# A shifted-window attention block with a mixture of four experts: a new order of the turn on every engine

## The chip, the cores and the metric

The kernel runs on one core of a Trainium2 chip. The metric is the time of one execution on the device in microseconds (us), lower is better. Times of the kernel before: three runs, median 4895.53 us, 4894.38 to 4896.74.

## The reference, cut to what matters

```python
x = x + conv(_ln_c(x), w_qkv, pos_emb, w_out, b_out)       # x: (16, 56, 56, 96)
t = tokens(x)
t = t + ffn(_ln_t(t), gate_w, gate_b, w1, b1, w2, b2)

def conv(x, ...):       # 7 x 7 windows, 12 heads of 32, image rolled by 3 rows and columns
    q, k, v = split(roll(x) @ w_qkv.T)
    dots = q @ k.T * scale + pos_emb[rel] + shift_mask
    out = softmax(dots) @ v
    return roll_back(out @ w_out.T + b_out)

def ffn(x, ...):        # 4 experts, the 2 best of each token by a softmax gate
    masked = normalised(top_2(softmax(x @ gate_w + gate_b)))
    h = gelu(x @ w1[e] + b1[e])                            # exact gelu, 96 -> 384
    return sum(masked[e] * (h[e] @ w2[e] + b2[e]) for e in range(4))
```

## The kernel before

The 16 images are cut into 128 strips of 7 rows. A strip is 8 windows of 7 x 7, 392 tokens, in four tiles of up to 112 rows. Each engine has its own program, a function `turn(d)`, run for d from -2 to 126; the middle ones (0 to 123) are a loop, the others are unrolled. In one turn four strips are in work at different stages: the down-projections of strip d, the out-projection, norm, gate and up-projections of strip d + 1, attention of strip d + 2, and the keys, queries and values of strip d + 3. The order within a turn is written out by hand in each engine's `turn`, and every engine does its steps strictly in that order, each behind its semaphore waits.

TensorE (PE) has these steps. `out_project` (L453) makes y. `ffn_down` (L479), four times, one per expert, writes bank 3 of PSUM. `scores` (L417), for four pairs of windows, write the two banks ps_s, which DVE's `logits` must have read before the next pair. `turn_probs` (L428) transposes the probabilities of a pair, `attend` (L444) multiplies them with the values. `first_norm` (T1) and `second_norm` (T2), both L387, transpose the normalised strip for the projections. `project` (k0 to k2, q0 to q2) and `ffn_up` (up0 to up11) are `product` (L380): three fp16 matmuls of 392 columns, high and low halves. `values` (L402) make v0 to v3. `gate_scores` is L380 too.

ScalarE (ACT) copies results out of PSUM (L616: xT, k, q, vd, probT, yb, tT), takes the exponentials of the softmax (L641, in place in prob) and the gelus (L672). VectorE (DVE) does the residual (L818), `norm_stats` and `centre` (L743 to L752), `normalise` (L760, for xhat and for that), the low halves of the fp16 pairs (L833), `logits` (L776 two reads of PSUM, L783 row maximum, L785 subtraction), `probabilities` (L793 row sum, L795 reciprocal, L797 multiply), `outputs_copy` (L808) and the gate's small operations (L825 to L872). GpSimd (POOL) makes the inverse roots (`root`, L993 and L995), the residual with its bias (`residual_copy`, xb, L998) and `combine`, three operations per expert (biased L1004, weighted L1010, acc L1014). SyncE (SP) issues the loads, the stores and the spread of the keys (k to kd, L306).

The two lists FRONT and TAIL give the order in which results take turns in the PSUM banks: FRONT alternates between banks 0 and 1, TAIL goes round banks 2 to 5, which it shares with attention (bank 2 its outputs, 4 and 5 the transposed probabilities) and with the down-projections (bank 3).

What `that` needs before PE can transpose it: y, then on DVE residual, statistics and `centre`, on POOL `root`, on DVE `normalise`:

```python
def second_norm(u, s):
    pe.wait_ge(that_done, s + 1)
    transpose_tiles(u, "T2", that, ident)
```

Of the kernel before, what the change touches and what calls it, by code (L numbers as in the profile page):

```python
# [65 lines left out]
FRONT_BANKS, TAIL_BANKS = (0, 1), (2, 3, 4, 5)  # L66
BANK_O, BANK_H, BANK_PT = 2, 3, (4, 5)
FRONT_UPS = 4
VALUES = [f"v{n}" for n in range(PAIRS)]
UPS = [f"up{n}" for n in range(UP)]  # L70
PREP = ["T1", "k0", "k1", "k2", "q0", "q1", "q2"] + VALUES
FRONT = ["y", "T2", "T1", "gate", "k0", "k1", "k2", "q0", "q1", "q2"] + UPS[:FRONT_UPS]
TAIL = VALUES + UPS[FRONT_UPS:]
FRONT_LAST = ["y", "T2", "gate"] + UPS[:FRONT_UPS]
FIRST_TURN = -2
assert len(FRONT) % 2 == 0 and len(TAIL) % 4 == 0 and len(UPS[FRONT_UPS:]) % 4 == 0
# [7 lines left out]
class Uses:  # L84
# [4 lines left out]
    def __init__(self, turn, back=0):  # L89
        self.front, self.tail = FRONT, TAIL  # L90
        self.turn = turn
        if not isinstance(turn, int):
            self.before = lambda per_turn, start: turn * per_turn + (1 - back) * per_turn + start
            self.odd = 0
            return
        turn = turn - back
        started = 0
        if turn <= FIRST_TURN:
            self.front, self.tail = PREP, []
            started = 0 if turn < FIRST_TURN else len(PREP)  # L100
        elif turn >= STRIPS - 3:
            self.front, self.tail = FRONT_LAST, UPS[FRONT_UPS:]
# [6 lines left out]
        self.tail_started = (max(full, 0) * len(TAIL) + last * len(UPS[FRONT_UPS:])) // 4  # L109
        self.before = None  # L110
# [22 lines left out]
def metaformer_block(nc, x, wqkvT, pos, masks, woT, b_out, gate_w, gate_b, w1, b1, w2, b2, eye, rolled, mirror, tri,  # L133
                     out):
    ctx = ExitStack()
    with ctx:
# [215 lines left out]
        def _(pe):  # L352
# [163 lines left out]
            keys(u, range(CHUNKS))  # L516
            queries(u, range(CHUNKS))
            for n in range(PAIRS):
                values(u, n)
# [3 lines left out]
            for p in range(2):  # L523
                scores(u, 0, p)

            def turn(d):
# [7 lines left out]
                if up:  # L534
                    out_project(u, d + 1)
                down(0)
                if attended:
                    scores(made, d + 2, 2)
                    turn_probs(made, d + 2, 0)
                down(1)  # L540
                if attended:
                    attend(made, d + 2, 0)
                    turn_probs(made, d + 2, 1)
                if up:
# [6 lines left out]
                if attended:  # L551
                    attend(made, d + 2, 1)
                if up:
                    gate_scores(u)
                if attended:
                    turn_probs(made, d + 2, 2)
                if prepared:
                    keys(u, (0, 1))
                if attended:
                    attend(made, d + 2, 2)  # L560
                if prepared:
                    keys(u, (2,))
                    queries(u, (0,))
# [3 lines left out]
                if prepared:  # L567
                    queries(u, (1, 2))
                if attended:
                    attend(made, d + 2, 3)  # L570
                if up:
                    ffn_up(u, (0,))
                if prepared:
                    scores(u, d + 3, 0)
                for n in range(PAIRS):
# [8 lines left out]
                if up:  # L584
                    ffn_up(u, range((FRONT_UPS + UP) // 2, UP))
# [14 lines left out]
        def _(act):  # L600
# [29 lines left out]
            def values_copy(u, n):  # L630
                ps = full(u, f"v{n}")
                for odd in range(2):
# [45 lines left out]
            chunk_copies(u, "k", k, range(CHUNKS))  # L678
            chunk_copies(u, "q", q, range(CHUNKS))
            for n in range(PAIRS):  # L680
                values_copy(u, n)
            act.wait_ge(halved, 2)

            def turn(d):
# [7 lines left out]
                if attended:  # L692
                    exponentials(d + 2, 0)
                    exponentials(d + 2, 1)
                down(0)
                if attended:
                    probT_copy(d + 2, 0)
                down(1)
                if attended:
                    probT_copy(d + 2, 1)  # L700
                if up:
                    tT_copy(u)
                if attended:
                    exponentials(d + 2, 2)
                if prepared:
                    xT_copy(u)
# [3 lines left out]
                if prepared:  # L710
                    chunk_copies(u, "k", k, (0, 1))
                if up:
                    gate_exponentials(u, d + 1)
                if attended:
                    exponentials(d + 2, 3)
                if prepared:
                    chunk_copies(u, "k", k, (2,))
                    chunk_copies(u, "q", q, (0,))
# [3 lines left out]
                if prepared:  # L722
                    chunk_copies(u, "q", q, (1, 2))
                if up:
                    gelus(u, (0,))
                for n in range(PAIRS):
                    if up and n + 1 < FRONT_UPS:
                        gelus(u, (n + 1,))
                    if prepared:
                        values_copy(u, n)  # L730
                if up:
                    gelus(u, range(FRONT_UPS, UP))
# [7 lines left out]
        def _(dve):  # L740
# [198 lines left out]
            for p in range(2):  # L939
                logits(0, p)  # L940

            def turn(d):
# [4 lines left out]
                if attended:  # L947
                    probabilities(d + 2, 0)
                if up:
                    norm_stats(x1, st2, mv2, stats2, mean2, d + 1)  # L950
                    centre(that, x1, mv2, mean2, centred2, d + 1)
                if attended:
                    probabilities(d + 2, 1)
                if up:
                    normalise(that, rs2, rstd2, centred2, that_done, d + 1)
                if attended:
                    logits(d + 2, 2)
                    outputs_copy(d + 2, 0)
                if up:
                    tT_low(u, d + 1)  # L960
                if prepared:
                    xT_low(u, d + 3)
                if attended:
                    probabilities(d + 2, 2)
                    outputs_copy(d + 2, 1)
                if up:
                    gate_logits(u, d + 1)
                if attended:
                    logits(d + 2, 3)
                    probabilities(d + 2, 3)  # L970
                    outputs_copy(d + 2, 2)
                    outputs_copy(d + 2, 3)
                if prepared:
                    logits(d + 3, 0)
                if up:
                    gate_weights(d + 1)
                if valid(d + 4):
                    dve.wait_ge(x_loaded, (d + 5) * 4 * 16)
                    norm_stats(x_in, st1, mv1, stats1, mean1, d + 4)
                    centre(xhat, x_in, mv1, mean1, centred1, d + 4)  # L980
                if prepared:
                    logits(d + 3, 1)
                if valid(d + 4):
                    normalise(xhat, rs1, rstd1, centred1, xhat_done, d + 4)
# [5 lines left out]
        def _(pool):  # L990
# [42 lines left out]
            def turn(d):  # L1033
                if valid(d + 1):
                    root(mv2, ve2, rs2, 1, mean2, var2, rstd2, d + 1)
                    copied(pool, Uses(d), "y")
                if valid(d + 2):
                    pool.wait_ge(xr_loaded, (d + 3) * 4 * 16)
                    residual_copy(d + 2)
                if valid(d):  # L1040
                    for e in range(E):
                        combine(d, e)
                if valid(d + 4):
                    root(mv1, ve1, rs1, 0, mean1, var1, rstd1, d + 4)
                if valid(d + 1):
# [56 lines left out]
```

## Time and profile before

| | |
|---|---|
| median of three runs | 4895.53 us |
| profiled execution | 4898.15 us |
| its span on the core | 4896.4 us |
| PE busy | 4780.1 us (98%) |
| DVE busy | 3612.3 us (74%) |
| ACT busy | 3009.0 us (61%) |
| POOL busy | 2273.3 us (46%) |
| granted clock of PE | 0.999 of full speed |

The profiled execution is one more run, with its own time; the span goes from the first to the last instruction that the profiler recorded. A busy share says how much of the span an engine had an instruction in work, not whether it could have been fed faster: matmuls are pipelined, and the end of each is modelled. In a timeline a row is one or several instructions of a kind (x12), with the time of the first one's start and the time from there to the end of the last one. The difference between the starts of two rows of one engine is what the first of them costs that engine.

### The profile page before, as it was taken

What the parts mean: (1) busy time and instruction counts of PE and PEld (TensorE: products, weight loads), DVE (VectorE), ACT (ScalarE), POOL (GpSimd) and SP (SyncE); (2) the same over time, 40 slices, a digit from 0 to 9 for tenths busy, and PEclk for the clock granted to TensorE, in tenths of its full rate; (3) what the DMA queues carried; (4) which work ended last, traced back from release to release, by engine and by line L of the source; (5) the groups of instructions that cost most, each with busy time, mean ns of one, the idle gap of its engine ahead of it and who ended that gap; (6) DMA issues with size and microseconds to landing.
All of it is one profiled execution on the core that took longest, in us unless ns stands there. A gap on an engine that the chain in (4) does not pass through costs nothing.

```text
span 4896.4 us, 143648 instructions
## 1 busy us (share of the span) xinstructions
PE 4780.1 (98%) x52484; PEld 3694.7 (75%) x52484; DVE 3612.3 (74%) x9383; ACT 3009.0 (61%) x6016; POOL 2273.3 (46%) x2444
## 2 busy tenths in 40 slices
PE   6999999999999999999999999999999999999998
PEld 4777777777777777777777777777777777777776
DVE  7777777777777777777777777777777777777775
ACT  3666666666666666666666666666666666666665
POOL 2444444444444444444444444544454445444544
PEclk9999999999999999999999999999999999999999
DMA  1111111111111111111111111111111111111110
GB/s 45 27 31 27 27 26 32 27 27 26 32 27 27 26 32 26 28 26 32 26 28 26 32 26 27 27 32 26 27 27 32 26 27 27 31 26 27 27 31 13
DMA packets 233620, 137.59 MB, mean 28 GB/s; under 512 B 183595, under 2 KB 233499, under 8 KB 233596
## 3 DMA queue, kind: packets, MB, share of 16 engines
q1 hardware_dynamic: 230744, 135.68, 11.7%
q10 hardware_dynamic: 2852, 1.58, 0.1%
q8 instruction: 16, 0.26, 0.0%
q14 instruction: 8, 0.07, 0.0%
HBM read 40.80 MB, written 19.27 MB: 12 GB/s over the span
## 4 chain that ended last, share of the span: by engine, by line
PE 66%; ACT 13%; DVE 7%; DMA 6%; SPq 4%; issue 4%; DVEq 0%; ACTq 0%; POOL 0%; POOLq 0%
PE mm L479 20%; PE mm L380 13%; PE ps_s L417 12%; ACT vd L616 9%; DMA kd<-k 6%; PE mm L453 6%; PE mm L444 5%; PE mm L428 5%; SPq L306 4%; ACT hT L672 3%; PE mm L387 3%; DVE prob L785 2%; DVE prob L776 2%; DVE rowmax L783 2%; PE mm L402 2%
## 5 line engine op out<-in xcount | busy, mean ns | idle before, releaser
L479 PE MATMUL mm<-w2s,hT 128*112 128x96 f32 x12288 | 1298.2, 262 | 3.0 <-ACT yb L616 2.9
L479 PEld LDWEIGHTS mm<-w2s,hT 128*112 128x112 f32 x12288 | 1258.1, 178 | 48.2 <-issue 39.6
L993 POOL TENSOR_TENSOR ve<-mv,eps 112x4 f32<-112x4 f32 x256 | 146.4, 572 | 1997.2 <-DVE mv L747 1997.1
L672 ACT ACTIVATE hT<-mm,drop 128x392 f32<-128x392 f32 x1536 | 825.9, 588 | 200.1 <-PE mm L380 189.1
L1004 POOL TENSOR_TENSOR biased<-yb,b2s 112x384 f32<-112x384 f32 x512 | 550.6, 1075 | 505.1 <-ACT yb L616 505.1
L616 ACT ACTIVATE yb<-mm 112x384 f32<-112x384 f32 x512 | 251.6, 491 | 832.0 <-PE mm L479 832.0
L616 ACT ACTIVATE probT<-mm 128x392 f32<-128x392 f32 (+1 forms) x1024 | 369.5, 413 | 612.1 <-PE mm L428 612.1
L776 DVE SCALAR_TENSOR_TENSOR prob<-ps_s,score_scale,bias 128x392 f32<-128x392 f32 (+1 forms) x1024 | 488.2, 518 | 315.0 <-PE ps_s L417 308.1
L417 PE MATMUL ps_s<-kd,q 128*64 128x196 f32 x6144 | 625.8, 337 | 22.5 <-DMA kd<-k 11.2
L1014 POOL TENSOR_TENSOR acc<-acc,weighted 112x384 f32<-112x384 f32 x512 | 626.5, 1224 | 40.1
L380 PE MATMUL mm<-tT_high,w_high 97*128 97x392 f16 x1536 | 517.2, 337 | 44.0 <-ACT vd L616 42.3
L417 PEld LDWEIGHTS ps_s<-kd,q 128*64 128x64 f32 x6144 | 395.6, 135 | 181.8 <-issue 107.7
L808 DVE COPY oT<-mm 128x294 f32<-128x294 f32 (+1 forms) x512 | 227.5, 444 | 380.2 <-PE mm L444 380.2
L380 PE MATMUL mm<-tT_low,w_high 97*128 97x392 f16 x1536 | 506.4, 330 | 0.0
L380 PE MATMUL mm<-tT_high,w_low 97*128 97x392 f16 x1536 | 506.4, 330 | 0.0
L616 ACT ACTIVATE vd<-mm 64x384 f32<-64x384 f32 x1024 | 493.6, 482 | 17.0 <-PE mm L402 3.7
L444 PEld LDWEIGHTS mm<-probT,vd 128*64 128x64 f32 x12288 | 401.2, 138 | 111.7 <-ACT probT L616 84.0
L793 DVE TENSOR_REDUCE rowsum<-prob 128x12 f32<-128x588 f32 x512 | 389.2, 760 | 116.6 <-ACT prob L641 99.5
L444 PE MATMUL mm<-probT,vd 128*64 128x49 f32 x12288 | 465.4, 225 | 3.9 <-ACT probT L616 2.5
L641 ACT ACTIVATE prob<-prob 128x588 f32<-128x588 f32 x512 | 346.2, 701 | 186.1 <-DVE prob L785 184.7
L428 PE MATMUL mm<-ident,prob 128*128 128x128 f32 x3072 | 446.7, 282 | 10.5 <-DVE prob L797 10.5
L1010 POOL TENSOR_TENSOR weighted<-biased,gate 112x384 f32<-112x384 f32 x512 | 428.4, 837 | 48.5
(126 smaller groups left out, 8327.9 us busy)
## 6 DMA issues: line engine op xcount, KB each, us to landing
kd<-k SPq DMA_DIRECT2D x512, 147.0 KB, 2.9
x_in<-in_x SPq DMA_DIRECT2D x384, 42.0 KB
xr<-in_x SPq DMA_DIRECT2D x384, 42.0 KB
out<-acc SPq DMA_DIRECT2D x384, 42.0 KB
x_in<-in_x SPq DMA_DIRECT2D x128, 21.0 KB
xr<-in_x SPq DMA_DIRECT2D x128, 21.0 KB
out<-acc SPq DMA_DIRECT2D x128, 21.0 KB
w1s<-in_w ACTq DMA_DIRECT2D x1, 576.0 KB
```

The costliest lines, as they stand in the source:

```text
L380: ins = nc.tensor.matmul(out, weights(w), inputs(x), start=start and n == 0, stop=stop and n == 2)
L417: ins = nc.tensor.matmul(o, q[:, c, w * N:w * N + SLOT], kd[:, c, :, w * N:w * N + N], start=True, stop=True)
L428: ins = nc.tensor.transpose(ps_pt[h // 4][:, (h % 4) * 128:(h % 4 + 1) * 128], prob[p][:, 2 * h:2 * h + 2, :], ident[:, :])
L444: ins = nc.tensor.matmul(o[r, h // 2, w2, :, :], vd[:, 2 * p + w2, h, :], probT[p % 2][:, h, w2, :], start=True, stop=True)
L479: ins = nc.tensor.matmul(ps_h[0:TP, t * C:(t + 1) * C], hT[:, e * EC + j, t * TP:(t + 1) * TP], w2s[:, e * EC + j, :], start=(j == 0), sto ...
L616: return nc.scalar.activation(dst, src, ACT.Copy)
L672: done(u, f"up{n}", nc.scalar.activation(hT[:, n, 0:T], ps[:, 0:T], ACT.Gelu, scale=drop[:, 1:2]))
L776: ins = nc.vector.scalar_tensor_tensor(b[:, 2 * HC * bank:2 * HC * bank + heads, 0:N], ps_s[bank][:, 0:heads * N].rearrange("p (h j) -> p ...
L793: nc.vector.tensor_reduce(rowsum[:, :], b[:, :, 0:N], AX.X, ALU.add).then_inc(sum_done, 1)
L1004: nc.gpsimd.tensor_tensor(biased[:, :, :], yb[e % 2][:, :, :], b2s[:, e:e + 1, :].broadcast_to([TP, TILES, C]), ALU.add).then_inc(biased_d ...
L1010: nc.gpsimd.tensor_tensor(weighted[:, :, :], biased[:, :, :], gate[:, :, e:e + 1].broadcast_to([TP, TILES, C]), ALU.mult).then_inc(weighte ...
L1014: nc.gpsimd.tensor_tensor(acc[:, :, :], acc[:, :, :], weighted[:, :, :], ALU.add).then_inc(acc_done, 1)
```

## The change

The steps of all engines stay the same; their order within a turn is another, and so is the sharing of PSUM banks. On PE, T1 goes to the front of the turn, behind y. Scores 2 of the next strip are made at the end of the turn with scores 0 and 1 (three of four), where before two were; scores 3 stands ahead of the second down-projection. Keys, queries and the four values stand between the steps of attention; the up-projections, all but the first, stand in groups of two or three with the scores between them. T2 goes behind attend 1. All twelve up-projections are in TAIL, on banks 3, 4, 5 and 2 in turn, and the values are in FRONT. ACT, DVE and POOL follow: POOL combines expert 0 ahead of the root, and its copy of the residual stands behind the second combine. The shapes of all products are as they were. A wait is new on ACT: a values copy waits until the attention of the strip before has read its pair.

```diff
-FRONT_BANKS, TAIL_BANKS = (0, 1), (2, 3, 4, 5)
+FRONT_BANKS, TAIL_BANKS = (0, 1), (3, 4, 5, 2)
...
-FRONT = ["y", "T2", "T1", "gate", "k0", "k1", "k2", "q0", "q1", "q2"] + UPS[:FRONT_UPS]
-TAIL = VALUES + UPS[FRONT_UPS:]
+FRONT = ["y", "T1", "k0", "k1", "k2", "q0", "T2", "v0", "q1", "q2", "gate", "v1", "v2", "v3"]
+TAIL = UPS
...
                 if up:
                     out_project(u, d + 1)
+                if prepared:
+                    first_norm(u, d + 3)
                 down(0)
                 if attended:
-                    scores(made, d + 2, 2)
+                    scores(made, d + 2, 3)
+                down(1)
+                if attended:
                     turn_probs(made, d + 2, 0)
-                down(1)
+                if prepared:
+                    keys(u, (0, 1))
                 if attended:
                     attend(made, d + 2, 0)
                     turn_probs(made, d + 2, 1)
-                if up:
-                    second_norm(u, d + 1)
-                if prepared:
-                    first_norm(u, d + 3)
-                if attended:
-                    scores(made, d + 2, 3)
-                down(2)
...
                 if prepared:
                     keys(u, (2,))
                     queries(u, (0,))
+                if attended:
+                    attend(made, d + 2, 1)
+                if up:
+                    second_norm(u, d + 1)
+                if prepared:
+                    values(u, 0)
+                down(2)
+                if attended:
+                    turn_probs(made, d + 2, 2)
...
-                for n in range(PAIRS):
-                    if up and n + 1 < FRONT_UPS:
-                        ffn_up(u, (n + 1,))
-                    if prepared:
-                        values(u, n)
-                if up:
-                    ffn_up(u, range(FRONT_UPS, (FRONT_UPS + UP) // 2))
-                if prepared:
-                    scores(u, d + 3, 1)
-                if up:
-                    ffn_up(u, range((FRONT_UPS + UP) // 2, UP))
+                if prepared:
+                    values(u, 3)
+                for p, ns in enumerate(((1, 2), (3, 4, 5), (6, 7, 8), (9, 10, 11))):
+                    if up:
+                        ffn_up(u, ns)
+                    if prepared and p < 3:
+                        scores(u, d + 3, p)
...
-            def values_copy(u, n):
+            def values_copy(u, n, s):
                 ps = full(u, f"v{n}")
+                if not first(s):
+                    act.wait_ge(heads_done, (s - 1) * PAIRS + n + 1)
...
             def turn(d):
+                if valid(d):
+                    combine(d, 0)
                 if valid(d + 1):
                     root(mv2, ve2, rs2, 1, mean2, var2, rstd2, d + 1)
                     copied(pool, Uses(d), "y")
+                if valid(d):
+                    combine(d, 1)
                 if valid(d + 2):
                     pool.wait_ge(xr_loaded, (d + 3) * 4 * 16)
                     residual_copy(d + 2)
                 if valid(d):
-                    for e in range(E):
-                        combine(d, e)
+                    combine(d, 2)
                 if valid(d + 4):
                     root(mv1, ve1, rs1, 0, mean1, var1, rstd1, d + 4)
+                if valid(d):
+                    combine(d, 3)
```

How the order moves on three engines, in the loop's turn. Rows between those shown are left out where a line of dots stands. The changed kernel's line numbers lie 6 higher on DVE and POOL from the logits on, and 2 higher on ACT.

On DVE, from the residual to the second copy of attention's output, before. `that<-that,rs` is the normalisation that T2 waits for, `prob<-prob,rowinv` ends the probabilities of a pair.

```order
L818 TENSOR_TENSOR x<-mm,xb 112x384
...
L797 TENSOR_TENSOR prob<-prob,rowinv 128x12x49
...
L752 TENSOR_TENSOR that<-x,mv 112x384
...
L797 TENSOR_TENSOR prob<-prob,rowinv 128x12x49
L760 TENSOR_TENSOR that<-that,rs 112x384
...
L785 TENSOR_TENSOR prob<-prob,rowmax 128x12x49
L808 COPY oT<-mm 128x3x7x14
```

The same stretch of DVE now:

```order
L824 TENSOR_TENSOR x<-mm,xb 112x384
...
L803 TENSOR_TENSOR prob<-prob,rowinv 128x12x49
...
L839 TENSOR_TENSOR xT_low<-mm,xT_high 96x392
...
L803 TENSOR_TENSOR prob<-prob,rowinv 128x12x49
...
L758 TENSOR_TENSOR that<-x,mv 112x384
...
L791 TENSOR_TENSOR prob<-prob,rowmax 128x12x49
L814 COPY oT<-mm 128x3x7x14
...
L803 TENSOR_TENSOR prob<-prob,rowinv 128x12x49
L766 TENSOR_TENSOR that<-that,rs 112x384
```

Between the centring (L752, L758) and the normalisation of `that` stood one pair's probabilities; now there stand a whole logits step, a copy and one pair's probabilities, and the low half of xT has moved ahead of the centring.

On POOL, the start of the turn before:

```order
L993 TENSOR_TENSOR ve<-mv,eps 112x4
L995 TENSOR_TENSOR rs<-ve,minus_half 112x4
L998 TENSOR_TENSOR xb<-xr,bos 112x384
L1004 TENSOR_TENSOR biased<-yb,b2s 112x384
L1010 TENSOR_TENSOR weighted<-biased,gate 112x384
L1014 TENSOR_TENSOR acc<-acc,weighted 112x384
```

And now:

```order
L1010 TENSOR_TENSOR biased<-yb,b2s 112x384
L1016 TENSOR_TENSOR weighted<-biased,gate 112x384
L1020 TENSOR_TENSOR acc<-acc,weighted 112x384
L999 TENSOR_TENSOR ve<-mv,eps 112x4
L1001 TENSOR_TENSOR rs<-ve,minus_half 112x4
L1010 TENSOR_TENSOR biased<-yb,b2s 112x384
L1016 TENSOR_TENSOR weighted<-biased,gate 112x384
L1020 TENSOR_TENSOR acc<-acc,weighted 112x384
L1004 TENSOR_TENSOR xb<-xr,bos 112x384
```

Three wide operations stand ahead of the root that the normalisation of `that` needs, and three more ahead of xb.

On ACT, the gelu phase before (vd is the copy of values, two instructions for each of four):

```order
L672 ACTIVATE hT<-mm,drop 128x392 x2
...
L616 ACTIVATE vd<-mm 64x12x32 x2
...
L672 ACTIVATE hT<-mm,drop 128x392
L616 ACTIVATE vd<-mm 64x12x32 x2
L672 ACTIVATE hT<-mm,drop 128x392
L616 ACTIVATE vd<-mm 64x12x32 x4
...
L672 ACTIVATE hT<-mm,drop 128x392 x4
```

And now:

```order
L616 ACTIVATE vd<-mm 64x12x32 x2
L674 ACT_TABLE_LOAD
L674 ACTIVATE hT<-mm,drop 128x392
L616 ACTIVATE vd<-mm 64x12x32 x2
L674 ACTIVATE hT<-mm,drop 128x392 x3
...
L674 ACTIVATE hT<-mm,drop 128x392 x4
```

One values copy is left between the gelus.

## Rows read from the trace of the kernel before

**Rows 1.** The page: busy time of each engine and its share of the span.

```profile
PE 4780.1 (98%) x52484; PEld 3694.7 (75%) x52484; DVE 3612.3 (74%) x9383; ACT 3009.0 (61%) x6016; POOL 2273.3 (46%) x2444
```

**Rows 2.** Timeline of PE, one turn: start us, us, line, output<-inputs, [idle before].

```profile
2408.12 2.51 PE L453 MATMUL mm<-wo,oT 128*112 128x96 f32 x24
...
2418.76 0.64 PE L387 MATMUL mm<-ident,that 112*96 112x112 f32 x4
2419.33 0.67 PE L387 MATMUL mm<-rolls,xhat 112*96 112x112 f32 x4
2419.93 1.22 PE L417 MATMUL ps_s<-kd,q 128*64 128x196 f32 x12
...
2425.77 0.33 PE L380 MATMUL mm<-xT_high,wqkv_high 96*128 96x392 f16 x1
...
2426.27 0.33 PE L380 MATMUL mm<-xT_high,wqkv_high 96*128 96x392 f16 x1
...
2426.86 0.91 PE L444 MATMUL mm<-probT,vd 128*64 128x49 f32 x24
...
2433.78 0.34 PE L380 MATMUL mm<-tT_high,w_high 97*128 97x392 f16 x1
...
2434.59 1.22 PE L417 MATMUL ps_s<-kd,q 128*64 128x196 f32 x12
...
2440.41 0.33 PE L380 MATMUL mm<-tT_high,w_high 97*128 97x392 f16 x1
...
2442.08 0.34 PE L380 MATMUL mm<-tT_high,w_high 97*128 97x392 f16 x1 [0.34 <-ACT vd L616]
...
2445.83 0.35 PE L453 MATMUL mm<-wo,oT 128*112 128x96 f32 x2
```

**Rows 3.** Timeline of DVE in the same turn.

```profile
2408.72 0.55 DVE L760 TENSOR_TENSOR xhat<-xhat,rs 112x384 f32<-112x384 f32 x1
2410.84 0.56 DVE L818 TENSOR_TENSOR x<-mm,xb 112x384 f32<-112x384 f32 x1 [1.58 <-PE mm L453]
2411.54 0.77 DVE L793 TENSOR_REDUCE rowsum<-prob 128x12 f32<-128x588 f32 x1
...
2413.29 0.73 DVE L743 BATCH_NORM_STATS2 st<-x 112x6 f32<-112x96 f32 x4
...
2415.01 0.76 DVE L793 TENSOR_REDUCE rowsum<-prob 128x12 f32<-128x588 f32 x1
...
2416.75 1.35 DVE L760 TENSOR_TENSOR that<-that,rs 112x384 f32<-112x384 f32 x1
2418.03 0.94 DVE L776 SCALAR_TENSOR_TENSOR prob<-ps_s,score_scale,bias 128x392 f32<-128x392 f32 x2
...
2419.81 0.77 DVE L785 TENSOR_TENSOR prob<-prob,rowmax 128x588 f32<-128x588 f32 x1
2420.50 0.46 DVE L808 COPY oT<-mm 128x294 f32<-128x294 f32 x1
2420.87 0.55 DVE L833 TENSOR_TENSOR tT_low<-mm,tT_high 96x392 f16<-96x392 f32 x1
...
2427.49 0.98 DVE L785 TENSOR_TENSOR prob<-prob,rowmax 128x588 f32<-128x588 f32 x1
```

**Rows 4.** Timeline of ACT in the same turn.

```profile
2413.03 0.49 ACT L616 ACTIVATE yb<-mm 112x384 f32<-112x384 f32 x1 [1.52 <-PE mm L479]
```

**Rows 5.** Timeline of POOL in the same turn.

```profile
2415.23 1.01 POOL L995 TENSOR_TENSOR rs<-ve,minus_half 112x4 f32<-112x4 f32 x1
2416.21 1.49 POOL L998 TENSOR_TENSOR xb<-xr,bos 112x384 f32<-112x384 f32 x1
2417.66 1.31 POOL L1004 TENSOR_TENSOR biased<-yb,b2s 112x384 f32<-112x384 f32 x1
...
2425.93 0.83 POOL L1010 TENSOR_TENSOR weighted<-biased,gate 112x384 f32<-112x384 f32 x1
2426.84 1.00 POOL L1014 TENSOR_TENSOR acc<-acc,weighted 112x384 f32<-112x384 f32 x1
```

More of the change, by code:

```diff
@@ L108, in __init__ @@
         self.started = started // 2
-        self.tail_started = (max(full, 0) * len(TAIL) + last * len(UPS[FRONT_UPS:])) // 4
+        self.tail_started = (max(full, 0) + last) * len(TAIL) // 4
         self.before = None
@@ L515, in _ @@
             pe.wait_ge(halved, 1)
-            keys(u, range(CHUNKS))
-            queries(u, range(CHUNKS))
-            for n in range(PAIRS):
+            keys(u, (0, 1, 2))
+            queries(u, (0,))
+            values(u, 0)
+            queries(u, (1, 2))
+            for n in range(1, PAIRS):
                 values(u, n)
@@ L522, in _ @@
             pe.wait_ge(halved, 2)
-            for p in range(2):
+            for p in range(3):
                 scores(u, 0, p)
@@ L677, in _ @@
             xT_copy(u)
[L678 to L681, printed above, removed]
+            chunk_copies(u, "k", k, (0, 1, 2))
+            chunk_copies(u, "q", q, (0,))
+            values_copy(u, 0, 0)
+            chunk_copies(u, "q", q, (1, 2))
+            for n in range(1, PAIRS):
+                values_copy(u, n, 0)
             act.wait_ge(halved, 2)
@@ L722, in turn @@
                 if prepared:
-                    chunk_copies(u, "q", q, (1, 2))
+                    values_copy(u, 2, d + 3)
                 if up:
                     gelus(u, (0,))
-                for n in range(PAIRS):
-                    if up and n + 1 < FRONT_UPS:
-                        gelus(u, (n + 1,))
-                    if prepared:
-                        values_copy(u, n)
+                if prepared:
+                    values_copy(u, 3, d + 3)
                 if up:
-                    gelus(u, range(FRONT_UPS, UP))
+                    gelus(u, range(1, UP))
             turns(act, turn)
@@ L938, in _ @@
             dve.wait_ge(bias_built, 1)
-            for p in range(2):
+            for p in range(3):
                 logits(0, p)
@@ L948, in turn @@
                     probabilities(d + 2, 0)
+                if prepared:
+                    xT_low(u, d + 3)
+                if attended:
+                    probabilities(d + 2, 1)
                 if up:
@@ L952, in turn @@
                 if attended:
-                    probabilities(d + 2, 1)
+                    logits(d + 2, 3)
+                    outputs_copy(d + 2, 0)
+                    probabilities(d + 2, 2)
                 if up:
@@ L980, in turn @@
                     centre(xhat, x_in, mv1, mean1, centred1, d + 4)
+                if attended:
+                    outputs_copy(d + 2, 2)
+                if up:
+                    gate_logits(u, d + 1)
+                    gate_weights(d + 1)
+                if attended:
+                    outputs_copy(d + 2, 3)
+                if prepared:
+                    logits(d + 3, 0)
+                if valid(d + 4):
+                    normalise(xhat, rs1, rstd1, centred1, xhat_done, d + 4)
                 if prepared:
                     logits(d + 3, 1)
-                if valid(d + 4):
-                    normalise(xhat, rs1, rstd1, centred1, xhat_done, d + 4)
+                    logits(d + 3, 2)
             turns(dve, turn)
```

70 lines of the change are left out of this document (27 added, 43 removed).

## The prediction

> **What bounds the kernel now.** The page's first table comes first: TensorE (PE) is busy for 98% of the span, the others for 74% and less [rows 1]. A busy PE need not be PE at its peak, so next comes PE's timeline over one turn of the loop, which is where a step's true price is read, from its start to the start of the next one. The reader is to see that one turn lasts 37.71 us (2408.12 to 2445.83), and that its steps follow each other almost without a gap [rows 2]. The exception is the gelu phase. Two up-projections in a row cost 1.67 us there (2440.41 to 2442.08), and the row says why: PE waits for ACT's copies of the values, L616. Two that wait for nothing cost 2 × 0.50 (2425.77 to 2426.27 for one) [rows 2]. That is 0.67 us lost. The first up-projection takes 0.81 us to the scores behind it (2433.78 to 2434.59), where a projection ahead of an fp32 step takes 0.59 (2426.27 to 2426.86), so 0.22 more is lost [rows 2]. PE's own work in a turn is therefore 37.71 - 0.89 = 36.82 us. The third view is the timeline of DVE and POOL. Each is off the bound today, and what counts is where they touch each other, below.
>
> **What the change takes out.** PE's steps stay the same in number and shape, so its 36.82 us stay. Of the four values copies on ACT, which stood between the gelus, one is left there; the other three stand beside down-projections and attention, where ACT now waits for PE. The 0.89 us of waits go: -0.89 × 125 full turns = -111 us. What hides the third logits in the gelu phase is the spacing of PE's steps. From the end of scores 0 to the start of scores 2 PE has two groups of three up-projections (0.50 + 0.50 + 0.59 each) and scores 1 (12 matmuls, 1.22 with the overlap at their end), some 4.3 us [rows 2]. In it DVE does logits 0 (2.47 us, 2418.03 to 2420.50), the normalisation of xhat (0.55) and the two PSUM reads of logits 1: about 1.0, since the reads and a row maximum take 1.78 together (2418.03 to 2419.81) and the maximum covers as many elements as the subtraction of 0.77 behind it, an estimate [rows 3]. That is 4.0 us and some tenths of waking up. It fits, narrowly, and I cost it at nothing, with 0.3 us as its upper bound. SP's keys move (the spread of kd) come about 10 us earlier against the scores that need them, though behind the loads of xr, so they cost nothing either.
>
> **What comes late instead.** The transpose of "that" (T2) needs the chain residual, norm statistics, root on POOL, normalisation, and on the strictly ordered DVE also everything that stands ahead of it. Count from the start of the out-projection y (2408.12).
>
> PE would reach T2 as follows. In the old order y, down, scores, turn, down, attend, turn take 10.64 us (2408.12 to 2418.76). The new order puts the same seven ahead of T2, plus the transposes of xhat (T1, 0.60, 2419.33 to 2419.93), two pairs of key and query projections (2 × 1.09, 2425.77 to 2426.86) and one more attend (0.91 less the 0.07 by which a step overlaps the next, as T1's 0.67 does: 0.84) [rows 2]. So PE is at T2 at 10.64 + 0.60 + 2.18 + 0.84 = 14.26 us.
>
> DVE starts its residual at 2.72 (2410.84), and that costs 0.70. Its prices by start to start: probabilities 1.75 (2411.54 to 2413.29), statistics and centring 1.72 (to 2415.01), logits 2.47, a copy of attention's output 0.37 (2420.50 to 2420.87), the low half of xT 0.47 (0.55 less the 0.08 by which operations overlap), the last multiply 0.55 [rows 3]. In the new order this gives 3.42, 5.17, 5.64 (probabilities 1), 7.39, 9.11 (logits 3), 11.58, then a wait of 0.17 for attend 0, 12.12 (probabilities 2), 13.87 and "that" at 14.42. With nothing in its way T2 is 0.2 us late, no more.
>
> But POOL gets in its way. The rows show an exclusive use of something by the two engines. DVE's multiply L760 takes 0.55 us on xhat and 1.35 us on "that" (2416.75 to 2418.10); there POOL runs xb from 2416.21 for 1.49 us. The subtraction L785 takes 0.77 alone (2419.81) and 0.98 when POOL's acc (2426.84 to 2427.84) overlaps it [rows 3, 5]. So a two-input DVE operation on SBUF that arrives during a wide POOL operation ends 0.63 us (588 elements) or 0.41 us (384 elements) after POOL's has ended. A wide POOL operation that arrives during such a DVE operation ends about 0.86 us after it: xb ends at 2417.70, 0.86 after the multiply of probabilities 1 (which ends 0.08 after the start of L760 at 2416.75). I take reads of PSUM and row reductions as not held: L776 takes its 0.94 from 2418.03 on while POOL has biased in work (2417.66, for 1.31) [rows 3, 5].
>
> In the old order POOL first makes the root and xb and starts to combine at 2417.66 [rows 5], when "that" is all but done. The new order starts combine 0 as soon as yb is there. The down copy starts 4.91 after y in the old order (2413.03) and 0.60 later in the new one, behind T1: 5.51, plus 0.49 [rows 4], so combine 0 starts at 6.1. From then on POOL is hardly free until T2. Biased, weighted and acc cost about 1.00, 0.83 and 1.00, a root 1.01 [rows 5], with 0.08 between. Laid out by hand, DVE meets it five times:
>
> 1. the multiply of probabilities 1, due 6.70, meets biased (to 7.08) and ends at 7.71, 0.24 late;
> 2. the centring, due 8.87, meets acc (to 9.49) and ends at 9.90, 0.47 more;
> 3. the subtraction of logits 3, due 11.60, meets biased of combine 1 (to 12.02; the root is between) and ends at 12.65, 0.28 more;
> 4. the multiply of probabilities 2, due 14.00, meets acc (to 14.43) and ends at 15.06, 0.29 more;
> 5. the last multiply, due 14.98, meets xb, which took its turn first as in the old order, ran to 15.92, and it ends at 16.33: 0.80 more.
>
> These are 2.08 us, and 0.17 of them fills the wait for attend 0. T2 starts at about 16.4 instead of 14.26. Attend 1 is itself held some tenths, since ACT now has the last exponential in front of its probT; that wait ends before T2's input is there, so it is not added. PE has nothing else to do: it takes its steps in order. A turn then costs 36.82 + (16.4 - 14.26) = 38.96 us, 1.25 more than now. The wait of 2.14 us is bounded from below by 0.2, no meeting at all, and from above by 2.84: a held operation runs its own full length after the release, 0.14 more for each of the five than the rows show. I take the middle value since it is laid out with the very lengths of [rows 3, 5].
>
> The Trainium skill, in "SBUF — State Buffer", section "SBUF: two separate sides", calls this an exclusive lock, held for the whole instruction by whichever of the two starts first, while the other fully blocks. The rows agree that one waits for the other, but a held operation ends earlier than its own full length after the release: 0.41 for 0.55, 0.63 for 0.77, 0.86 for 1.00. Read to the letter, with the full length after each release, the Trainium skill's rule makes the sum 88 us higher, 5135; the rows decide.
>
> **Sum.** 125 full turns × 1.25 = +156 us. Turn -1 has neither down-projections nor combines: by the same layout its T2 comes at 14.4, and it loses two whole downs behind it. The last turns have no keys and values to make. I take -5 us for these edges, between -10 and +3, an estimate. Against the profiled execution, 4898.15 us, that is 5049; it lies 2.6 above the median of the runs, so I predict 5047 us.
>
> **Rivals.**
> - A, the other side, faster: the meetings do not happen (POOL slips into DVE's gaps, or its first combine starts after the centring). T2 then waits 0.2, a turn costs 37.02, the time is 4895.5 - 86 - 5 = 4805. It decides where DVE loses less than about 0.8 us to POOL: then the 0.89 won outweighs it. For it speaks that the chain has just enough room without POOL; against it, that POOL has some 8 wide operations between 6.1 and 16 and DVE five of the two-input kind. 13%.
> - B: only the meetings with xb and with one acc occur, 1.1 us: T2 at 15.4, a turn of 37.96, 4922. 11%.
> - C: more than the forecast. Every held operation costs 0.14 more (0.7 us a turn, 5135), or scores 2 waits for logits 1 as well (0.3 us a turn, 5085). The first of the two is what the rule of the Trainium skill gives to the letter; the chance rests on the rows, where three held operations in three ended sooner. 10%.
> - D: the change does not do what it says, the waits of the gelu phase stay because logits and not values copies now hold the banks: with the contention on top 5047 + 50 to 111. 2%.
> - Forecast, four or five meetings of about the size above: 5000 to 5080. 64%.
>
> The range 4915 to 5120 takes in the forecast, B and the lower part of C; A and the far end stay out. The likeliest case's own range is 5000 to 5080. A measurement here can tell about 0.2%, 10 us. Faster by over that: A and a small part of B, 0.16. Same: 0.02. Slower: 0.82.
>
> **What would show it.** Right: in the timeline of PE, T2 is preceded by an idle time of 1.3 to 1.7 us released by DVE "that", attend 1 by one of some tenths, and the up-projections show none. "That" L766 starts about 15 us after y and takes 1.2 to 1.4 us; the centring of x1 takes about 1.0 instead of 0.56; a turn lasts 38.9. The waits from the values copies leave the list. Wrong: T2 follows attend 1 directly and DVE's two-input operations keep 0.77 and 0.55 (rival A), or idle time appears at scores 1 and 2.

## The result, and the profile after

| | before | after |
|---|---|---|
| median | 4895.48 us (4 runs) | 5228.18 us (4 runs, 5222.35 to 5232.09) |
| ratio of after to before | | 1.068, 95% interval 1.066 to 1.070 |
| span of the profiled execution | 4896.4 us | 5230.3 us |
| granted clock of PE, mean | 0.999 | 0.964 |
| turn of the loop | 37.7 us | 40.6 us in 102 of 125 full turns (41.9 in the first of them), 39.0 in 23 |

The change is slower, as forecast, but by 333 us and not by 151, and the time lies above the range. The page of the profile after, first the row that answers to [rows 1], then the chain of work that ended last:

```profile
PE 4920.8 (94%) x52484; PEld 3869.0 (74%) x52484; DVE 3712.7 (71%) x9383; ACT 2997.8 (57%) x6016; POOL 2164.1 (41%) x2444
...
PE 65%; DVE 25%; issue 9%; DVEq 1%; POOL 0%; ACT 0%; POOLq 0%
```

PE is busy for 140 us more than before with the same 52484 matmuls. Waiting would lower its share and leave its busy time alone; more busy time for the same work means that some of the work ran slower. DVE holds a quarter of the last chain.

PE's timeline of the changed kernel, the turn that starts at 2405.52, and from 2568.04 on a turn of the rarer kind, 39.0 us (start us, us, line, output<-inputs, what ended the idle time before it). It answers to [rows 2]:

```profile
2405.52 2.51 PE L452 MATMUL mm<-wo,oT 128*112 128x96 f32 x24
...
2419.61 0.91 PE L443 MATMUL mm<-probT,vd 128*64 128x49 f32 x24 [0.53 <-ACT probT L616]
2422.00 0.67 PE L386 MATMUL mm<-ident,that 112*96 112x112 f32 x4 [1.49 <-DVE that L766]
...
2423.43 3.97 PE L478 MATMUL mm<-w2s,hT 128*112 128x96 f32 x24
2427.23 0.82 PE L427 MATMUL mm<-ident,prob 128*128 128x128 f32 x6
...
2446.12 0.74 PE L452 MATMUL mm<-wo,oT 128*112 128x96 f32 x6
...
2568.04 0.64 PE L452 MATMUL mm<-wo,oT 128*112 128x96 f32 x5
...
2584.51 0.67 PE L386 MATMUL mm<-ident,that 112*96 112x112 f32 x4 [1.49 <-DVE that L766]
...
2585.73 2.60 PE L478 MATMUL mm<-w2s,hT 128*112 128x96 f32 x24
2588.17 0.82 PE L427 MATMUL mm<-ident,prob 128*128 128x128 f32 x6
...
2607.06 0.64 PE L452 MATMUL mm<-wo,oT 128*112 128x96 f32 x5
```

T2 starts 16.48 us after y in the first turn and 16.47 in the second, behind 0.53 us of idle time ahead of attend 1 and 1.49 ahead of T2 itself. The second turn takes 39.02 us, the first 40.60. Most of the difference of 1.58 stands in one step: the 24 matmuls of the third down-projection take 3.80 us (2423.43 to 2427.23) where they take 2.44 in the other turn (2585.73 to 2588.17). Another 0.21 stands just ahead of it, from T2 on (1.43 against 1.22). Nothing is waited for in either. The windows view of the same stretches (us, busy time of each engine, then PEclk, the granted clock) says what is slower:

```profile
core 0: us, PE busy (x) PEld busy (x) DVE busy (x) ACT busy (x) POOL busy (x), PEclk, DMA share, GB/s
2405.52:2420.45 14.93, 14.39 (x161) 12.25 (x160) 13.06 (x28) 9.02 (x18) 8.36 (x9) 1.00 0.00 0
2420.45:2422.00 1.55, 0.06 (x3) 0.01 (x1) 1.55 (x3) 0.00 (x0) 1.00 (x1) 1.00 0.00 0
2422.00:2423.50 1.50, 1.50 (x17) 1.01 (x17) 1.43 (x4) 0.49 (x1) 0.00 (x0) 0.81 0.24 57
2423.50:2427.40 3.90, 3.90 (x27) 3.90 (x27) 2.59 (x12) 0.97 (x2) 0.00 (x0) 0.63 0.59 138
...
2584.50:2590.00 5.50, 5.49 (x54) 4.52 (x56) 4.04 (x15) 2.93 (x7) 0.99 (x1) 1.00 0.50 116
```

PE's clock is at full, 2.4 GHz, up to T2 and falls to 1.2 GHz behind it (a mean of 0.81 and 0.63 in stretches of which a part is at half), although PE has not a gap left there. The mean of 0.964 over the span amounts to (1 - 0.964) / 0.5 × 5230 = 377 us at the lower level. The Trainium skill says in "TensorE: Matmul & The Clock Gate", Part 1, that the low clock is the default and that activity releases it; by that, idle time of PE can cost more than itself. The rows agree: 1.36 us more for the third down-projection, behind the gap.

DVE, where it meets POOL in the same turn (timelines, as in [rows 3] and [rows 5]):

```profile
2412.21 1.05 DVE L803 TENSOR_TENSOR prob<-prob,rowinv 128x588 f32<-128x588 f32 x1
...
2414.42 1.03 DVE L758 TENSOR_TENSOR that<-x,mv 112x384 f32<-112x384 f32 x1
...
2417.15 1.06 DVE L791 TENSOR_TENSOR prob<-prob,rowmax 128x588 f32<-128x588 f32 x1
...
2419.55 1.05 DVE L803 TENSOR_TENSOR prob<-prob,rowinv 128x588 f32<-128x588 f32 x1
2420.53 1.34 DVE L766 TENSOR_TENSOR that<-that,rs 112x384 f32<-112x384 f32 x1
```

```profile
2411.64 1.00 POOL L1010 TENSOR_TENSOR biased<-yb,b2s 112x384 f32<-112x384 f32 x1 [10.80 <-ACT yb L616]
...
2414.04 1.00 POOL L1020 TENSOR_TENSOR acc<-acc,weighted 112x384 f32<-112x384 f32 x1
...
2416.58 1.00 POOL L1010 TENSOR_TENSOR biased<-yb,b2s 112x384 f32<-112x384 f32 x1
...
2418.98 0.99 POOL L1020 TENSOR_TENSOR acc<-acc,weighted 112x384 f32<-112x384 f32 x1
2419.93 1.52 POOL L1004 TENSOR_TENSOR xb<-xr,bos 112x384 f32<-112x384 f32 x1
```

Each of the five begins inside a POOL operation and ends 0.62 to 0.63 us (588 elements) or 0.41 to 0.42 us (384) behind that one's end. From y on they end at 7.74, 9.93, 12.69, 15.08 and 16.35 us; the prediction had 7.71, 9.90, 12.65, 15.06 and 16.33.

### The profile page after: what moved, and what is told of

It reads as the page before. It is cut to its first block, busy times and chain, and to the rows that moved or that the text cites. A ratio compares the mean times of both kernels' runs of the same rounds, so it can differ in the third digit from the quotient of the medians.

```text
span 5230.3 us, 144156 instructions
## 1 busy us (share of the span) xinstructions
PE 4920.8 (94%) x52484; PEld 3869.0 (74%) x52484; DVE 3712.7 (71%) x9383; ACT 2997.8 (57%) x6016; POOL 2164.1 (41%) x2444
## 3 DMA queue, kind: packets, MB, share of 16 engines
q10 hardware_dynamic: 2852, 1.58, 0.1%
## 4 chain that ended last, share of the span: by engine, by line
PE 65%; DVE 25%; issue 9%; DVEq 1%; POOL 0%; ACT 0%; POOLq 0%
PE mm L379 20%; PE mm L478 16%; PE ps_s L416 8%; PE mm L401 6%; PE mm L452 6%; DVE rowsum L799 5%; PE mm L443 4%; DVE that L766 3%; PE mm L427 3%; DVE prob L803 3%; DVE prob L782 2%; DVE rowmax L789 2%; DVE rowinv L801 2%; PE mm L386 2%; DVE st L749 2%
## 5 line engine op out<-in xcount | busy, mean ns | idle before, releaser
L1010 POOL TENSOR_TENSOR biased<-yb,b2s 112x384 f32<-112x384 f32 x512 | 511.3, 999 | 2444.2 <-ACT yb L616 2444.2
L478 PE MATMUL mm<-w2s,hT 128*112 128x96 f32 x12288 | 1488.5, 284 | 2.8 <-ACT yb L616 2.7
L478 PEld LDWEIGHTS mm<-w2s,hT 128*112 128x112 f32 x12288 | 1403.0, 196 | 87.0 <-issue 48.2
L674 ACT ACTIVATE hT<-mm,drop 128x392 f32<-128x392 f32 x1536 | 811.5, 587 | 298.5 <-PE mm L379 293.8
L1016 POOL TENSOR_TENSOR weighted<-biased,gate 112x384 f32<-112x384 f32 x512 | 521.7, 1019 | 48.5
L1020 POOL TENSOR_TENSOR acc<-acc,weighted 112x384 f32<-112x384 f32 x512 | 510.2, 996 | 40.2
L803 DVE TENSOR_TENSOR prob<-prob,rowinv 128x588 f32<-128x588 f32 x512 | 466.5, 911 | 17.7
L791 DVE TENSOR_TENSOR prob<-prob,rowmax 128x588 f32<-128x588 f32 x512 | 433.0, 846 | 17.4
L427 PE MATMUL mm<-ident,prob 128*128 128x128 f32 x3072 | 430.7, 277 | 2.9 <-DVE prob L803 2.9
```

Source lines behind the costliest of these rows:

```text
L427: ins = nc.tensor.transpose(ps_pt[h // 4][:, (h % 4) * 128:(h % 4 + 1) * 128], prob[p][:, 2 * h:2 * h + 2, :], ident[:, :])
L478: ins = nc.tensor.matmul(ps_h[0:TP, t * C:(t + 1) * C], hT[:, e * EC + j, t * TP:(t + 1) * TP], w2s[:, e * EC + j, :], start=(j == 0), sto ...
L674: done(u, f"up{n}", nc.scalar.activation(hT[:, n, 0:T], ps[:, 0:T], ACT.Gelu, scale=drop[:, 1:2]))
L803: nc.vector.tensor_tensor(b[:, :, 0:N], b[:, :, 0:N], rowinv.rearrange("p (h o) -> p h o", o=1).broadcast_to([128, HEADS, N]), ALU.mult).t ...
L1010: nc.gpsimd.tensor_tensor(biased[:, :, :], yb[e % 2][:, :, :], b2s[:, e:e + 1, :].broadcast_to([TP, TILES, C]), ALU.add).then_inc(biased_d ...
L1016: nc.gpsimd.tensor_tensor(weighted[:, :, :], biased[:, :, :], gate[:, :, e:e + 1].broadcast_to([TP, TILES, C]), ALU.mult).then_inc(weighte ...
```

## The experiments

Each kernel is compared with runs of the kernel before on the same chip. All but one start from the changed kernel; the run with POOL's new order in the kernel before starts from that. Turns and idle times are those of each kernel's profiled execution.

**The idle time filled: nine matmuls.** The matmuls write to the bank that T2 then overwrites.

```diff
             def second_norm(u, s):
+                ps = take(u, "T2")
+                for n in range(9):
+                    nc.tensor.matmul(ps[:, 0:T], wqkv_hl[0][:, 0:128], xT[0][:, 0:T], start=True, stop=True)
                 pe.wait_ge(that_done, s + 1)
```

> The changed kernel, with nine extra fp16 matmuls of 392 columns (0.166 us each, 1.5 us) issued between attend 1 and T2's wait, into the bank that T2 overwrites; everything else as it is. Theory (the wait ahead of T2 costs itself, 2.1 us a turn, and behind it PE's clock falls to half in 102 of 125 turns, 1.61 us each time): T2 still starts 16.5 us after y, the granted clock stays at full, nearly every turn takes 39.0 us, 5060 to 5070 us in all. Rival (the 1.6 us behind T2 are something else, such as a late input or a busy bank): the turns stay at 40.6, 5228 us, or rise by what the extra matmuls take.

Measured: 5056.93 us, ratio 1.033 (1.031 to 1.035), granted clock 0.999, all full turns 38.94 to 38.97 us, T2 at 16.42. A kernel with more work is 171 us faster, 3 us below the range expected. The clock theory holds, and the rival is out.

**Four matmuls.** The same edit with range(4).

> The same with four extra matmuls (0.67 us), so that some 0.9 us of the wait ahead of T2 stays idle, beside the 0.5 us ahead of attend 1. Clock theory: fewer turns at half clock than the 102 of the changed kernel, the time between 5065 and 5228 us. If idle time counts by its sum only, some turns stay at 40.6. Rival (another cause): 5228.

Measured: 5057.91 us, ratio 1.034 (1.032 to 1.035), no full turn above 38.97. PE's timeline:

```profile
2419.24 0.91 PE L443 MATMUL mm<-probT,vd 128*64 128x49 f32 x24 [0.51 <-ACT probT L619]
2420.08 0.84 PE L490 MATMUL mm<-xT_high,wqkv_high 96*128 96x392 f16 x4
2421.57 0.68 PE L386 MATMUL mm<-ident,that 112*96 112x112 f32 x4 [0.66 <-DVE that L769]
```

0.66 us ahead of T2 and 0.51 ahead of attend 1 are still idle, and the clock does not fall. The expectation of a time between the two was too cautious.

**The same four matmuls where PE is not idle**, ahead of values 0.

```diff
                 ps = take(u, f"v{n}")
+                if n == 0:
+                    for _ in range(4):
+                        nc.tensor.matmul(ps[:, 0:T], wqkv_hl[0][:, 0:128], xT[0][:, 0:T], start=True, stop=True)
```

> The changed kernel with the same four extra matmuls as in the run of four, but behind T2, ahead of values 0, where PE is not waiting: the idle time ahead of T2 stays 1.5 us whole. Clock theory (it is the idle stretch that lets the clock fall): most turns still fall to half clock, and the time rises by the extra matmuls' 0.67 us a turn, 84 us, and a little for those that run at half clock: 5290 to 5330 us. Rival (the mere extra work keeps the clock up): the slow turns vanish, 5140 to 5150 us.

Measured: 5406.26 us, ratio 1.104 (1.103 to 1.106), granted clock 0.949. 28 of the 125 full turns take 39.8 us, the other 97 take 41.4 or 43.0. So extra work as such does not keep the clock up; of the two places tried, only the one in the gap does. The size was off, 76 us above the range expected: that counted on low clock of the old length. In the turns of 43 us nearly all of the third down-projection and the work around it run at 1.2 GHz:

```profile
2631.60:2640.00 8.40, 8.36 (x51) 7.22 (x52) 4.07 (x15) 1.95 (x4) 0.31 (x1) 0.59 0.37 90
```

That window of 8.4 us, which starts with T2, has a mean of 0.59. Why the low clock lasts longer with this placing is open; no run separates the causes.

**POOL waits for that.**

```diff
-                if valid(d):
-                    combine(d, 0)
                 if valid(d + 1):
                     root(mv2, ve2, rs2, 1, mean2, var2, rstd2, d + 1)
                     copied(pool, Uses(d), "y")
+                    pool.wait_ge(that_done, d + 2)
                 if valid(d):
+                    combine(d, 0)
                     combine(d, 1)
                 if valid(d + 2):
```

> The changed kernel with another order on POOL: root first, then a wait until that is normalised, then combine 0, combine 1, xb, combine 2, root, combine 3. Contention theory (the five meetings of DVE's two-input operations with POOL's wide ones make T2 late): that is done 14.4 to 14.6 us after y, T2 waits at most 0.4 us, no half clock, a turn of 37.0 to 37.3 us, 4805 to 4850 us in all, faster than both kernels. Rival 1 (DVE's new order is too long by itself): T2 stays near 16 us after y, above 5000 us. Rival 2 (POOL's work, pushed back by 8 us, now holds something later, the gate's last operation or the store): a new wait at the end of the turn, 4850 to 5000 us.

Measured: 4930.52 us, ratio 1.007 (1.006 to 1.009). T2 starts 14.60 us after y with 0.20 us of idle time, granted clock 0.998: the first half came as expected, and rival 1 is out. The turns took 37.8 or 38.1 us (one 38.6), though. That is in the range of rival 2 and of its kind, as POOL's late work holds something, but neither the gate nor the store. PE's timeline shows the new wait, and SP's what is behind it:

```profile
2405.57 1.22 PE L416 MATMUL ps_s<-kd,q 128*64 128x196 f32 x12 [0.57 <-DMA kd<-k]
```

```profile
2398.37 2.11 SPq L309 DMA_DIRECT2D xr<-in_x  x4
2400.62 2.57 SPq L305 DMA_DIRECT2D kd<-k  x4
```

SP issues the spread of the keys behind the load of xr, and that waits until POOL has made xb, now late in the turn: xb starts 21.2 us after y here and 14.4 in the changed kernel. Scores 0, the first of the next strip, wait for the keys.

**xb first.** POOL's turn begins with the wait for y's reader and with xb, then come root, the wait for that, combine 0, 1, 2, root, combine 3.

```diff
-                if valid(d):
-                    combine(d, 0)
                 if valid(d + 1):
-                    root(mv2, ve2, rs2, 1, mean2, var2, rstd2, d + 1)
                     copied(pool, Uses(d), "y")
-                if valid(d):
-                    combine(d, 1)
                 if valid(d + 2):
                     pool.wait_ge(xr_loaded, (d + 3) * 4 * 16)
                     residual_copy(d + 2)
+                if valid(d + 1):
+                    root(mv2, ve2, rs2, 1, mean2, var2, rstd2, d + 1)
+                    pool.wait_ge(that_done, d + 2)
                 if valid(d):
+                    combine(d, 0)
+                    combine(d, 1)
                     combine(d, 2)
```

> As the run with POOL waiting for that, but xb made first in POOL's turn, as soon as the residual has read the old one, so that SP can load xr and spread the keys early; then root, the wait for that, combine 0, 1, 2, root, combine 3. Theory (the 0.67 us that the first scores waited for kd in that run come from SP's queue, where the spread stands behind the load of xr, which waits for xb): the wait is gone, T2 still waits 0.3 us, a turn of 37.1 to 37.3 us, 4815 to 4840 us. Rival (the late keys have another cause, or xb early meets DVE's multiply of probabilities 0 and costs as much): 4880 us or more.

Measured: 4839.80 us, ratio 0.989 (0.987 to 0.991), turns of 37.24 to 37.28 but for the first, 37.07. On SP the spread now starts 13.7 us after y instead of 24.7 (the turns start at 2348.04 here and at 2375.93 there):

```profile
2361.77 2.57 SPq L305 DMA_DIRECT2D kd<-k  x4
```

The wait for kd is gone, and the kernel is 1.1% faster than the kernel before.

**Combine made narrow.** Every operation of combine has 4 columns of one tile instead of 384 over four tiles. The first of the three:

```diff
-                nc.gpsimd.tensor_tensor(biased[:, :, :], yb[e % 2][:, :, :],
-                                        b2s[:, e:e + 1, :].broadcast_to([TP, TILES, C]),
+                nc.gpsimd.tensor_tensor(biased[:, 0, 0:4], yb[e % 2][:, 0, 0:4],
+                                        b2s[:, e, 0:4],
                                         ALU.add).then_inc(biased_done, 1)
...
```

> The changed kernel with combine's three operations cut to one tile and four columns, in the same order; it leaves out the bias, the gate's weight and the sum of the experts for all other columns. xb stays as wide as it was. Contention theory: no meeting is left but the one with xb, which now comes before that is due; T2 waits at most 0.5 us, a turn of 37.0 to 37.3, 4800 to 4850 us. Rival (order of DVE and not contention): T2 near 16 us after y, above 5000 us.

Measured: 4818.51 us, ratio 0.984 (0.982 to 0.986), full turns of 37.13 or 37.14 us (the first 37.07), T2 14.60 after y with 0.20 us of idle time, none ahead of attend 1. The order on DVE and PE is that of the change. DVE's timeline has the held operations at their own lengths again:

```profile
2341.04 0.77 DVE L803 TENSOR_TENSOR prob<-prob,rowinv 128x588 f32<-128x588 f32 x1
...
2342.96 0.56 DVE L758 TENSOR_TENSOR that<-x,mv 112x384 f32<-112x384 f32 x1
...
2348.26 0.55 DVE L766 TENSOR_TENSOR that<-that,rs 112x384 f32<-112x384 f32 x1
```

0.77, 0.56 and 0.55 stand for 1.05, 1.03 and 1.34. So the contention with combine's operations, and not the length of DVE's new order, makes T2 late.

**that ahead of the probabilities of pair 2 on DVE**, POOL as changed.

```diff
                     outputs_copy(d + 2, 0)
-                    probabilities(d + 2, 2)
                 if up:
                     normalise(that, rs2, rstd2, centred2, that_done, d + 1)
                 if attended:
+                    probabilities(d + 2, 2)
                     outputs_copy(d + 2, 1)
```

> The changed kernel with one swap on DVE: the normalisation of that ahead of the probabilities of pair 2, behind the first copy of attention's output. POOL as changed. Theory: three of the five meetings stay ahead of T2 (multiply 1, centring, subtraction), the normalisation now meets weighted and ends 13.8 us after y, before PE is at T2; only the 0.5 us ahead of attend 1 is left, no half clock, a turn of 37.3 to 37.5 us, 4845 to 4875 us, faster than the kernel before. Rival (contention with POOL follows wherever it stands, or probabilities 2 come too late for their transposes): a turn above 37.8, slower than before.

Measured: 4869.40 us, ratio 0.995 (0.994 to 0.997), turns of 37.46 to 37.50, no half clock in them. T2 follows attend 1 directly; the 0.53 us ahead of attend 1 stay. One swap of two neighbours turns 333 us lost into 23 won, though all five of DVE's operations are still held (1.05, 1.02, 1.06, 0.81 and 1.47 us).

**POOL's old order in the changed kernel** (root, xb, combine 0 to 3, root).

> The changed kernel with POOL's turn in the order of the kernel before (root, xb, combine 0 to 3, root). Laid out with the same lengths: meetings of DVE with xb, biased, weighted and acc remain, that is done 15.6 us after y, T2 waits 1.3 to 1.4 us, a turn of 38.2 us and 4955 us at full clock; above that only if PE's clock falls behind the wait, up to 5110. Rival (POOL's new order alone makes the contention): T2 waits 0.3 us, 4820 us.

Measured: 5061.22 us, ratio 1.034 (1.032 to 1.036), granted clock 0.980. T2 starts 15.79 us after y, behind 1.39 us of idle time and none ahead of attend 1; 70 full turns take 38.3 us and 55 take 40.0. The rival is out. Undoing that part alone takes away a third of the wait and half of the slow turns.

**POOL's new order in the kernel before.** Combine 3 stands ahead of the second root there.

```diff
+                if valid(d):
+                    combine(d, 0)
                 if valid(d + 1):
                     root(mv2, ve2, rs2, 1, mean2, var2, rstd2, d + 1)
                     copied(pool, Uses(d), "y")
+                if valid(d):
+                    combine(d, 1)
...
                     residual_copy(d + 2)
                 if valid(d):
-                    for e in range(E):
-                        combine(d, e)
+                    combine(d, 2)
+                if valid(d):
+                    combine(d, 3)
```

> The kernel before with POOL's new order alone (combine 0, root, combine 1, xb, combine 2, combine 3, root: the last two in the old order, since the gate's last operation waits for combine 3 and stands ahead of what root needs). Contention theory: root stands behind combine 0, and DVE's multiply of probabilities 1 and the normalisation each meet a wide operation; that is done 11.9 us after y instead of 10.0, T2 starts 1.3 us late, a turn of 39.0 us, 5055 us, more if the clock falls. Rival (POOL's order matters only with the rest of the change): 4895 us.

Measured: 5065.63 us, ratio 1.035 (1.032 to 1.039); T2 starts 11.95 us after y instead of 10.64, most turns take 38.8 us and 10 take 40.5. The four runs spread from 5049 to 5082 us, and the longer ones have the lower granted clock, 0.996 down to 0.990. DVE's and POOL's timelines, in a turn that starts at 2401.36:

```profile
2409.30 1.42 DVE L797 TENSOR_TENSOR prob<-prob,rowinv 128x588 f32<-128x588 f32 x1
2411.98 1.28 DVE L760 TENSOR_TENSOR that<-that,rs 112x384 f32<-112x384 f32 x1 [1.26 <-POOL rs L995]
```

```profile
2409.10 0.99 POOL L1014 TENSOR_TENSOR acc<-acc,weighted 112x384 f32<-112x384 f32 x1
...
2411.85 0.99 POOL L1004 TENSOR_TENSOR biased<-yb,b2s 112x384 f32<-112x384 f32 x1
```

The multiply meets acc, the normalisation first waits for the root behind it and then meets biased. POOL's order alone costs 3.5%, the few turns at low clock among it.

**Both cures**: that early on DVE, and xb first with the wait on POOL.

> The changed kernel with both cures: that normalised ahead of the probabilities of pair 2, and POOL with xb first, root, the wait for that, then the combines. Contention theory: no wide operation of POOL meets DVE ahead of that, which is done about 12.8 us after y; PE waits neither at attend 1 nor at T2, a turn of 36.9 to 37.1 us, 4790 to 4815 us. Rival (combine 0 now starts earlier and meets the multiply of probabilities 2 and later work that someone waits for): 4830 us or more.

Measured: 4785.80 us, ratio 0.978 (0.976 to 0.979), turns of 36.86 to 36.89, 108 us faster than the kernel before on the same chip, 442 faster than the change and 4 below the range expected. Neither attend 1 nor T2 has idle time in front of it:

```profile
2331.40 0.91 PE L443 MATMUL mm<-probT,vd 128*64 128x49 f32 x24
2332.24 0.67 PE L386 MATMUL mm<-ident,that 112*96 112x112 f32 x4
```

## Why the prediction was off, by its own steps

- PE's own work, 36.82 us a turn, and the 0.89 us of waits that leave: right in size. The turn without waits measures 36.87 (both cures). Not all of it came from the values copies, though: ahead of scores 0 PE lost the 0.22 us to the spread of the keys. The chain through the turn of the kernel before has it in this order:

```profile
2431.59 2.88 DMA kd<-k
2434.47 0.12 issue
2434.59 1.22 PE ps_s L417 x12
```

In the changed kernel the spread starts 18.4 us after y instead of 21.5, and scores 0 wait for it no more.
- The third logits in the gelu phase at nothing: right, scores 2 wait at most 0.01 us in the changed kernel. Up to 0.3 us had been allowed for as a bound; other orders on POOL come near it, 0.12 us a turn with xb first and up to 0.32 in the turns of 38.1 us with POOL waiting for that, where DVE's logits 1 end the wait.
- T2 without contention 0.2 us late: right; it idles 0.20 with the narrow combine, whose 4818.51 us stand 14 above the 4805 of that rival.
- The five meetings and T2 at 16.4: right, each within 0.05 us, T2 at 16.48. The narrow combine and the runs that move POOL's work show that they are the cause.
- Some tenths ahead of attend 1 that add nothing: right, 0.53 us. The reason given, ACT's order alone, is not enough: with the same order on ACT the wait is gone in the narrow combine and in every run in which POOL waits for that. The meetings make it too.
- The fate of a held operation against the letter of the Trainium skill's rule: the rows decide for the shorter form, in five of five. The Trainium skill's lock ("SBUF — State Buffer", "SBUF: two separate sides") is borne out as to who waits for whom; with the narrow combine DVE's operations keep 0.77, 0.56 and 0.55 us.
- A turn of 38.96 us, 36.82 + (16.4 - 14.26): **the step that failed**. It added the wait to 36.82 us of work as though that work kept its price. In 23 of 125 turns it does (39.01 us). In the other 102 PE's clock falls to half behind the wait, and they cost 1.63 us more on average. 125 × 39.01 would make 4876 us of full turns, and 5042 are measured: 166 us. With nine matmuls in the gap the full turns take 4869: 173 less, these 166 and 0.06 us in each of the 125 (7 us). No rival named the clock, and the range's upper end, 5120, counted only DVE's waits.
- The edges, -5 us: they measure +4. Turn -1 fell from 37.81 to 34.95, but the start, the last turn with attention and the end rose by 0.9, 1.5 and 4.7 us.
- The spread of the keys behind the load of xr at nothing: right for the change, by a margin that the prediction did not price. With xb 6.8 us later (POOL waits for that) it became the next wait.

Together: the two profiled executions lie 334 us apart. Of these, 164 are 125 times the longer turn at full clock (1.31 us; forecast 156), 166 the low clock (forecast none), and 4 the edges (forecast -5).

## What to carry to other kernels

Where TensorE is the bound, price a wait of it twice: the wait itself, and what its clock then does to the work behind it; look at the granted clock of the stretches behind the gap, and where a gap can't be closed, try to put work into it, not behind it. Before moving work of GpSimd ahead in a turn, lay its wide operations beside VectorE's operations with two inputs in SBUF and count the meetings ahead of whatever TensorE waits for next; a swap of two neighbours on VectorE, or a wait on GpSimd, may be all that it takes. And follow each moved step through every queue that waits for it, as here xr and kd behind xb.

## What the runs showed that was not expected

An idle time of 1.49 us ahead of T2, with 0.53 shortly before, sends the clock to half in 102 of 125 turns; 1.39 us alone (T2's wait with POOL's old order) in 55; 1.15 us (POOL's new order in the kernel before) in 10; 0.66 and 0.51 us (four matmuls in the gap) in none; 0.53 us alone (that early) in none. The turns of either kind are otherwise equal to within 0.1 us, so the same wait is answered in two ways. In the changed kernel one turn at full clock follows four or five slowed ones; the runs here do not explain this pattern. The low clock comes only after the wait is over, while PE is fully busy, and slows the third down-projection from 2.44 to 3.80 us. And with extra work behind the wait, not in it, the low clock lasts longer: 5406 us, 94 more than the extra work itself explains.
